# Expert sums accumulated in the output rows, and a later wait for masked scores

## The edit

Two parts. In the attention, TensorE's wait for the masked scores stood ahead of the four output products; it now stands ahead of the third, except in the first steps, where there are no output products. In the experts, `total_rows` is gone: the residual is stored to the output, and the slots accumulate there. The empty places of an expert's last slot can no longer point at spare rows; each now gets the row of a token that the expert does not serve, and adds zero to it. To find these rows VectorE builds marks and TensorE sums them (14 small products), and after the list is read back VectorE works out the row numbers in `know_rows`, which GpSimd did in three instructions before. Gather and accumulation use the same row numbers.

```diff
 # latent attention, TensorE
+                    if i == 2 and begun(o.back(-2)):
+                        pe.wait_ge(masked_ready, o.back(-2).count(TPB, TPB))
                     rows = slice(P * i, P * i + P)
                     three(psum[:, bank, :], o_hi[:, rows], o_lo[:, rows], wvo_hi[:, slot, :],
...
-                if begun(n):
+                if begun(n) and not begun(o):
                     pe.wait_ge(masked_ready, n.count(TPB, TPB))
 # experts, SyncE
-            bases = total_rows[0:TOKENS].rearrange("(b t p) n -> b p t n", b=BATCH, p=P)
+            bases = out.rearrange("b (t p) n -> b p t n", p=P)
...
-                if b == 0:
-                    sp.dma_start(total_rows[TOKENS:TOKENS + P], x_res[:, 0, :]).then_inc(base_stored, 16)
...
             sp.wait_ge(ys_added, 16 * SLOTS)
-            final = out.rearrange("b s n -> (b s) n")
-            for part in range(4):
-                part_rows = slice(part * SEQ, part * SEQ + SEQ)
-                sp.dma_start(final[part_rows], total_rows[part_rows]).then_inc(stored, 16)
-            sp.wait_ge(stored, 16 * 4)
 # GpSimd
-            pool.wait_ge(list_loaded, 16)
-            pool.tensor_copy(to_row[:], listed[:, :, 0]).then_inc(rows_known, 1)
-            pool.tensor_scalar(listed[:, :, 0], listed[:, :, 0], float(TOKENS - 1), None, ALU.min)\
-                .then_inc(rows_known, 1)
-            pool.wait_ge(rows_known, 2)
-            pool.tensor_copy(from_row[:], listed[:, :, 0]).then_inc(rows_known, 1)
-            pool.wait_ge(rows_known, 3)
+            pool.wait_ge(rows_known, 1)
...
-                pool.indirect_dma_start(total_rows, row_of(to_row[:, s:s + 1]), ys, None, compute_op=ALU.add)\
+                pool.indirect_dma_start(final, row_of(token_row[:, s:s + 1]), ys, None, compute_op=ALU.add)\
 # VectorE, in the routing, after `place`
+                for i in range(TPB):
+                    dve.wait_ge(xn_stored[i], 16 * BATCH)
+                own.inc(dve.tensor_tensor(free_rank[:], token, ahead[:, two], ALU.subtract))
+                done(dve.tensor_scalar(picked[:, two], picks[:, two], 0.5, None, ALU.is_lt))
+                done(dve.scalar_tensor_tensor(out=free_rank[:], in0=free_rank[:], scalar=1.0, in1=picked[:, two],
+                                              op0=ALU.add, op1=ALU.mult))
+                for t in range(2):
+                    dve.tensor_tensor(free_marks[:, t], free_rank[:, t, :].unsqueeze(2).broadcast_to([P, ROUTED, P]),
+                                      count_up, ALU.is_equal).then_inc(free_marked, 1)
...
+                dve.wait_ge(free_made, 1)
+                own.inc(dve.tensor_copy(free_of[:], route_bank(FREE_AT, ROUTED)))
 # VectorE, after the last block's split and ahead of the last residual adds
+            def know_rows():
+                by_expert = slot_marks.rearrange("p (e s) -> p e s", e=ROUTED)
+                by_slot = slot_marks.rearrange("p (s e) -> p s e", e=ROUTED)
+                done(dve.tensor_tensor(by_expert, slot, start[:].unsqueeze(2).broadcast_to([P, ROUTED, SLOTS]),
+                                       ALU.is_equal))
+                dve.wait_ge(list_loaded, 16)
+                own.inc(dve.tensor_scalar(is_empty, row_listed, TOKENS - 0.5, None, ALU.is_gt))
+                done(dve.tensor_tensor(by_expert, by_expert,
+                                       row_listed.unsqueeze(1).broadcast_to([P, ROUTED, SLOTS]), ALU.mult))
+                done(dve.tensor_reduce(first_of[:, 0, :], by_expert, AX.X, ALU.add))
...
+                done(dve.tensor_tensor(by_slot, started[:], first_of[:, 1:2, :].broadcast_to([P, SLOTS, ROUTED]),
+                                       ALU.mult))
+                done(dve.tensor_reduce(spare, by_slot, AX.X, ALU.add))
...
+                dve.tensor_copy(token_row[:], spare).then_inc(rows_known, 1)
...
             for _ in routing:
                 pass
+            know_rows()
             for i, bank in enumerate(SHARED_OUT):
 # TensorE, block 5 of the shared expert
+                if g == 5:
+                    pe.wait_ge(free_marked, 2)
+                    for e in range(ROUTED):
+                        for i in range(2):
+                            ins = pe.matmul(route_bank(FREE_AT + e, 1), free_marks[:, i, e, :],
+                                            table[:, K_TOKEN + i:K_TOKEN + i + 1], start=i == 0, stop=i == 1)
+                    ins.then_inc(free_made, 1)
```

More of the change, by code:

```diff
@@ L1791 @@
 K_SLOT = K_TOKEN + TILES
-K_COLS = K_SLOT + SLOTS
+K_COUNT = K_SLOT + SLOTS
+K_COLS = K_COUNT + P
 def mixture_of_experts(nc, x_res, ident, weights, gate_w, gate_b, select_b, constants, list_start, home, slot_list,
-                       total_rows, out):
+                       out):
     with ExitStack() as ctx:
@@ L1809, in mixture_of_experts @@
         SHARED_OUT = (2, 3, 4, 5)
-        PLACE_AT, COUNT_AT = TILES * EXPERTS, 2 * TILES * EXPERTS
+        PLACE_AT, COUNT_AT, FREE_AT = TILES * EXPERTS, 2 * TILES * EXPERTS, 2 * TILES * EXPERTS + EXPERTS
         raw = sb("e_raw", [P, 3, KD, D])
@@ L1868, in mixture_of_experts @@
         listed = sb("e_listed", [P, SLOTS, 2])
-        from_row = sb("e_from_row", [P, SLOTS], mybir.dt.int32)
-        to_row = sb("e_to_row", [P, SLOTS], mybir.dt.int32)
+        token_row = sb("e_token_row", [P, SLOTS], mybir.dt.int32)
+        free_of = sb("e_free_of", [P, ROUTED])
+        first_of = sb("e_first_of", [P, 2, ROUTED])
+        free_rank = sb("e_free_rank", [P, 2, ROUTED])
+        marks = rows[:].rearrange("p t n -> p (t n)")
+        free_marks = marks[:, 0:2 * ROUTED * P].rearrange("p (t e u) -> p t e u", t=2, e=ROUTED)
+        slot_marks = marks[:, 0:SLOTS * ROUTED]
+        is_empty, spare = (marks[:, SLOTS * (ROUTED + i):SLOTS * (ROUTED + i + 1)] for i in (1, 2))
         share_now = sb("e_share_now", [P, 1])
-        started = sb("e_started", [1, SLOTS, ROUTED])
+        started = sb("e_started", [P, SLOTS, ROUTED])
         turn = sb("e_turn", [1, SLOTS])
@@ L1909, in mixture_of_experts @@
         rows_known = sem("e_rows_known")
+        free_marked = sem("e_free_marked")
+        free_made = sem("e_free_made")
         shared_up = sem("e_shared_up")
@@ L1934, in mixture_of_experts @@
         ys_added = sem("e_ys_added")
-        stored = sem("e_stored")
         block = ctx.enter_context(nc.Block())
@@ L2030, in _ @@
                     load_weights(n, m)
+            sp.wait_ge(w_loaded[2], 16 * EXPERTS)
+            sp.wait_ge(base_stored, 16 * BATCH)
             sp.wait_ge(ys_added, 16 * SLOTS)
-            final = out.rearrange("b s n -> (b s) n")
-            for part in range(4):
-                part_rows = slice(part * SEQ, part * SEQ + SEQ)
-                sp.dma_start(final[part_rows], total_rows[part_rows]).then_inc(stored, 16)
-            sp.wait_ge(stored, 16 * 4)
-            sp.wait_ge(w_loaded[2], 16 * EXPERTS)
         @block.gpsimd
@@ L2065, in _ @@
             entries = entry[:].rearrange("p t c v -> p (t c) v")
+            final = out.rearrange("b s n -> (b s) n")
             pool.wait_ge(list_begun, 16)
@@ L2085, in gather @@
                     pool.wait_ge(x_turned, s)
-                pool.indirect_dma_start(xs, None, home, row_of(from_row[:, s:s + 1])).then_inc(xs_loaded, 16)
+                pool.indirect_dma_start(xs, None, home, row_of(token_row[:, s:s + 1])).then_inc(xs_loaded, 16)
             def add_rows(s):
@@ L2097, in _ @@
             gather(1)
-            pool.wait_ge(base_stored, 16 * (BATCH + 1))
+            pool.wait_ge(base_stored, 16 * BATCH)
             gather(2)
@@ L2314, in route @@
                                               op0=ALU.mult, op1=ALU.add))
+                two = slice(0, 2)
+                token = table[:, K_TOKEN:K_TOKEN + 2].unsqueeze(2).broadcast_to([P, 2, ROUTED])
+                for i in range(TPB):
[4 more added lines that the diff above has]
+                                              op0=ALU.add, op1=ALU.mult))
+                count_up = table[:, K_COUNT:K_COUNT + P].unsqueeze(1).broadcast_to([P, ROUTED, P])
+                for t in range(2):
+                    dve.tensor_tensor(free_marks[:, t], free_rank[:, t, :].unsqueeze(2).broadcast_to([P, ROUTED, P]),
+                                      count_up, ALU.is_equal).then_inc(free_marked, 1)
                 for c in range(TOP_K):
@@ L2323, in route @@
                 dve.tensor_copy(target_row[:], target[:].rearrange("p t c -> p (t c)")).then_inc(targets_ready, 1)
-                slot = table[0:1, K_SLOT:K_SLOT + SLOTS].unsqueeze(2).broadcast_to([1, SLOTS, ROUTED])
-                done(dve.tensor_tensor(started[:], slot, start[0:1, :].unsqueeze(1).broadcast_to([1, SLOTS, ROUTED]),
+                slot = table[:, K_SLOT:K_SLOT + SLOTS].unsqueeze(2).broadcast_to([P, SLOTS, ROUTED])
+                done(dve.tensor_tensor(started[:], slot, start[:].unsqueeze(1).broadcast_to([P, SLOTS, ROUTED]),
                                        ALU.is_ge))
```

(28 more changed lines are left out.)

## The computation

```python
# latent attention, 16 heads
scores = einsum('bqhd,bkhd->bhqk', qf, kf) * scale       # causal mask, softmax -> p
o = einsum('bhqk,bkhd->bqhd', p, v)
x = x + o.reshape(B, T, H * D_V) @ Wo
# mixture of experts: one shared expert, 7 routed ones, top 3 of each token
output = _expert_ffn(x, Ws1, Wsg, Ws2)
for e in range(NUM_ROUTED):
    w_e = jnp.sum(topk_probas * (topk_idxs == e), axis=-1)
    output = output + _expert_ffn(x, W1[e], Wg[e], W2[e]) * w_e[..., None]
x = x + output
```

## The kernel as it stood

| | |
|---|---|
| median of 3 runs | 2518.27 us (2514.73 to 2519.19) |
| the profiled execution, its own time | 2517.42 us |
| its span in the profile | 2515.3 us |
| mean granted TensorE clock | 0.949 |
| TensorE (PE) busy | 2202.8 us, 88% |
| VectorE (DVE) busy | 1410.5 us, 56% |
| ScalarE (ACT) busy | 1038.5 us, 41% |
| GpSimd (POOL) busy | 405.3 us, 16% |
| line 2437, the three largest groups of expert products | 187.5 + 182.9 + 182.6 us |

### Profiler output for the unedited kernel

The page is one execution under the profiler, slowest core; times in us unless marked ns, Lnnn a source line. Parts: engine busy times, 40 slices in busy tenths (PEclk is TensorE's granted clock), DMA queues, the critical chain, the costliest instruction groups (busy, mean ns, idle before and its releaser), DMA issues. The chain is left out here.

```text
span 2515.3 us, 39272 instructions
## 1 busy us (share of the span) xinstructions
PE 2202.8 (88%) x12094; PEld 1827.4 (73%) x12095; DVE 1410.5 (56%) x3122; ACT 1038.5 (41%) x2327; POOL 405.3 (16%) x491
## 2 busy tenths in 40 slices
PE   5787787489998769999999999999699899999995
PEld 4565665367776657888888888888478688788784
DVE  3645546577775557777687777777552422422421
ACT  3745738144443444444444444444421322422421
POOL 0100101243431220000000000000106122322321
PEclk8889898789999889999999999999899899999998
DMA  5131321300000001011000100000312543533434
GB/s 175 43 71 29 92 52 46 134 1 0 0 0 17 24 26 30 22 35 30 17 25 21 34 19 28 25 22 9 105 72 49 142 107 58 154 58 56 105 57 100
DMA packets 60827, 131.36 MB, mean 52 GB/s; under 512 B 16224, under 2 KB 18784, under 8 KB 57072
## 3 DMA queue, kind: packets, MB, share of 16 engines
q1 hardware_dynamic: 47088, 101.80, 13.7%
q0 software_dynamic: 13632, 28.37, 6.4%
HBM read 83.17 MB, written 27.11 MB: 44 GB/s over the span
## 5 line engine op out<-in xcount | busy, mean ns | idle before, releaser
L2437 PE MATMUL e_psum<-e_w_hi,e_xt_hi 128*128 (+1 forms) x464 | 187.5, 404 | 14.3 <-DVE e_w_lo L2356 7.2
L2437 PE MATMUL e_psum<-e_w_hi,e_xt_lo 128*128 (+1 forms) x464 | 182.9, 394 | 0.0
L2437 PE MATMUL e_psum<-e_w_lo,e_xt_hi 128*128 (+1 forms) x464 | 182.6, 393 | 0.0
L364 DVE CUSTOM_DVE_ANT_0 a_masked<-a_psum,a_mask 128x256 f32<-128x256 f32 (+3 forms) x256 | 115.0, 486 | 105.5 <-PE a_psum L476 96.3
L1509 ACT ACTIVATE d_probs<-d_probs,d_low 128x128 f32<-128x128 f32 (+3 forms) x256 | 142.3, 556 | 75.4 <-DVE d_low L1597 75.3
L1626 DVE SCALAR_TENSOR_TENSOR x_res<-d_psum,d_rinv,x_res 128x512 f32<-128x512 f32 x256 | 172.7, 737 | 1.1 <-PE d_psum L1644 1.1
L488 PE MATMUL a_psum<-ident,a_probs 128*128 128x128 f32 x640 | 97.0, 307 | 64.2 <-DVE a_probs_t L379 36.0
L309 ACT ACTIVATE a_probs<-a_masked,a_low 128x256 f32<-128x256 f32 (+3 forms) x256 | 140.4, 561 | 8.9 <-DVE a_low L364 8.9
L2415 DVE TENSOR_TENSOR e_product<-e_gated,e_psum 128x512 f32<-128x512 f32 x54 | 37.1, 687 | 186.2 <-PE e_psum L2437 186.2
L2042 POOL MEMSET e_minus_half<- 128x4 f32 x1 | 0.1, 102 | 864.9 <-POOLq L68 864.9
L488 PEld LDWEIGHTS a_psum<-ident,a_probs 128*128 128x128 f32 x640 | 83.1, 159 | 76.9 <-ACT a_probs_t L285 48.2
(11 more groups left out here) (338 smaller groups left out, 6394.1 us busy)
## 6 DMA issues: line engine op xcount, KB each, us to landing
e_raw<-d_weights_dram SPq DMA_DIRECT2D x24, 1024.0 KB, 7.1
head_raw<-c_heads_dram SPq DMA_DIRECT2D x16, 768.0 KB, 4.3
a_q_stack<-a_qk_hi SPq DMA_DIRECT2D x32, 256.0 KB, 3.7
a_xn<-b_weights_dram SPq DMA_DIRECT2D x8, 1024.0 KB, 7.2
b_raw<-b_weights_dram SPq DMA_DIRECT2D x8, 1024.0 KB, 4.9
a_q_stack<-a_qk_lo SPq DMA_DIRECT2D x16, 256.0 KB, 4.4
d_z_even<-d_z_lo SPq DMA_DIRECT2D x64, 64.0 KB, 2.0
d_z_odd<-d_z_lo SPq DMA_DIRECT2D x64, 64.0 KB, 2.0
```

The lines of the kernel that those rows point to most:

```text
L364: dve.tensor_tensor_reduce(masked[:, h % 2, o:o + w], psum[:, bank, c:c + w], mask[:, o:o + w], -(HS ** -0.5), -MASKED, ALU.add, ALU.min, ...
L2437: ins = pe.matmul(out, a, c, start=first and i == 0, stop=last and i == 2)
```

## Measured

The edit saved 0.81% of the run time.

| | before | after |
|---|---|---|
| median | 2518.73 us (4 runs, 2514.73 to 2521.19) | 2497.72 us (4 runs, 2492.89 to 2501.61) |
| ratio, 95% interval | | 0.9919 [0.9897, 0.9941] |
| the profiled execution, its own time | 2517.42 us | 2492.89 us |
| its span | 2515.3 us | 2491.1 us |
| TensorE busy | 2202.8 us | 2191.6 us |

A forecast was written before the change was run, and what follows sets the result against it. The prediction took TensorE to set the pace wherever the change acts. It summed -5 - 14.4 + 8.5 + 1 + 3 = -7 us, from 2518.3 to 2511.3 us, and predicted 2511 us, range 2503 to 2520.

The forecast's parts named there:

- 2 us net from the experts: Experts and block end: 14.4 us saved at the end, against 8.5, 1 and 3 us lost ahead of it.
- The attention's gain: Attention: wait moved behind two of four output products hides at most 8.4 us, 1.4 a wait; 5 us taken off.
- named waits for the masked scores: Attention: TensorE waits for the masked scores six times, 15.5 us in all.
- The end: End of kernel: the output copy's issues, 2.4 us, and SyncE's 12.0 us wait for it go, 14.4 us together.
- The way to the first routed product: Ahead of routed experts: `know_rows` delays the first gather, moving the first expert product from 1973.75 to about 1982, 8.5 us lost.
- the bound of 4.65: First gather: its landing takes at most the 4.65 us of the last accumulation.
- The counting products: Experts: fourteen counting products cost TensorE about 3 us, 0.11 to 0.4 us each.
- the way to slower that the prediction named: Marks delay shared expert's split 4 us, gather starts 5 us later, attention gives nothing: adds 14 us, 2525 us; slower 0.12.
- The 1 us for a lower clock after the longer idle: Ahead of routed experts: a longer idle of TensorE may leave it at its lower clock, 1 us lost.

## Review

### Why the prediction was wrong

The kernel became faster, as forecast, but by 21.0 us and not by 7: the ratio was 0.9919 [0.9897, 0.9941]. The main cause is the moved wait in the attention. Alone it brought 2513.99 us down to 2495.05 us, while the change in the experts alone gave nothing (2516.31 us, 2.3 us more; ratio 1.0011 [1.0000, 1.0022]). The prediction expected 5 us from the attention and 2 us net from the experts (14.4 less at the end, 12.5 more on the way there).

- **The attention's gain, put at 5 us and at most 8.4, was 21.8 us.** This is the step that failed. It took the 15.5 us of named waits for the masked scores as all there was, and asked how much of them two output products can cover. Two things were not in that sum, though the prediction did reckon with a lower clock behind a longer idle in the experts.
  - *The clock behind the stall.* In five steps, those in which the attention's loop comes round to a new pass, TensorE stood idle for 2.8 to 3.1 us behind its transpositions, and soon after ran at the lower of its two levels (1.2 instead of 2.4 GHz) for a while; products of 512 columns started 0.43 instead of 0.23 us apart, and the granted clock was 0.77 over the next 7.5 us. After the change these idles are 1.2 to 1.4 us and the clock stays at 1.00. A run that broke up the idle with products made twice, and saved no work, took 8.7 us off these five steps. The masked scores came 0.9 us sooner there, so some 8 us are the price of the clock, shown apart from that of the wait; 7.5 us at 0.77 five times over give 8.6 us. The Trainium skill says in "TensorE: Matmul & The Clock Gate", "What's actually happening", that the clock is throttled by default and activity releases it. The trace agrees in that the clock fell behind the idles (0.77) and stayed at 1.00 where they were broken up; that the lower level is the default no run here shows.
  - *Short waits in every step.* A run with the wait moved in the first step of each pass alone brought the attention from 831.2 to 817.0 us and left the other steps at 715.7 us (716.1 before); with the wait moved everywhere they took 707.5 us. So about 8 us came from the ordinary steps, where the first output product started 0.05 to 0.37 us later before the change. The list of TensorE's products names none of these waits, as the row of the transpositions is drawn past the end of them. The list of its weight loads, which the prediction did not use, has the longer ones: 0.33 to 0.35 us ended by the masks in six steps, and some 0.2 us without a named reason in 18 more. The Trainium skill says in "Perfetto Trace Analysis", "Tensor Engine Instruction (MATMUL, LD_WEIGHTS)", that the profiler estimates the end of a product; the trace agrees: ten transpositions are drawn 1.25 us long, while a product that follows them without a wait starts after 1.01 us.
  - What is left of the gain, 5 to 6 us (21.8 less some 8 and 8), is the part of the five named waits that the two products cover. That is near the 5 us forecast, which was a choice below the bound of 8.4 and not worked out.
- **The end, put at 14.4 us less, was 8.7 us less.** The copy's issues and the wait for it did go. But GpSimd's drain at the end of the block takes 5.69 us; it had run hidden beside the copy, and now the block waits for it. The prediction had no term for what ends behind the copy.
- **The way to the first routed product, put at 8.5 us more, was 8.0 us more** (3.3 us from the last product of the shared expert before, 11.3 after). `know_rows`, VectorE's new steps ahead of the first gather, took 4.83 us against 5 forecast, and the gather released TensorE after 3.33 us, inside the bound of 4.65.
- **The counting products, fourteen small ones that TensorE makes for the row numbers, put at 3 us, took about 3.1 us.** From the attention's last residual add to the last shared product the kernel after needs 189.3 us against 186.0, and 186.0 with the change in the experts alone; the granted clock of that stretch was 0.92, 0.93 and 0.94, so how much longer the products alone make it is not shown. VectorE's marks held it up by no more than these 3 us, if at all, and the way to slower that the prediction named did not come about.
- **The 1 us for a lower clock after the longer idle** cannot be told apart: the routed stage took 518.3 us before and 518.4 us after, and 520.8 us with the attention's part alone, where the idle is as before.

Two misses partly cancelled: the end gave 5.7 us less than forecast, the attention 16.8 us more.

Why VectorE is late at a new pass of the loop is not shown. In that step of the kernel before it stands still for 2.28 and 1.11 us with nothing that its rows name as the reason:

```profile
1245.52 0.69 DVE L1587 TENSOR_TENSOR d_o_lo<-d_psum,d_o_hi 128x512 fp32r<-128x512 f32 x1 [2.28 <-issue]
...
1247.87 0.56 DVE L1597 CUSTOM_DVE_ANT_0 d_probs<-d_psum,d_mask 128x384 f32<-128x384 f32 x1 [1.11 <-issue]
```

The five long steps have the same two stops, of 2.3 to 2.6 and 1.1 to 1.2 us. The DMA queues show one thing beside them: three transfers of the kind "instruction" from 1243 to 1249 us, 2.4 us apart, and three at each of the five returns, against none from 1231 to 1237 us, in the step before, and single ones elsewhere in the pass:

```profile
q14 instruction: 3, 0.02, 1.4%
```

So fetching instructions at the loop's return may be the reason, but the rows do not say which engine the transfers serve, and a loop without the return was not tried.

### What to carry to other kernels

A stall of TensorE is worth more than its own length where the granted clock falls behind it: look at the clock of the microseconds after the stall before pricing a change that shortens it, and if the wait cannot be moved, work that breaks up the idle may pay even when it is thrown away. The list of waits of TensorE's products holds only idles that outlast the drawn end of the product before, so read the list of its weight loads too, and compare start times over many steps. Before taking a last transfer off the end, look at what the other queues do beside it, since the next longest of them becomes the end.

### What the runs showed of the hardware

- All five idles of 2.8 to 3.1 us in the loop of the kernel before, each behind ten transpositions, were followed by a stretch at half clock, and so were the five of 2.8 to 3.3 us with the experts' part alone. None of the idles of 1.1 to 1.5 us in their place, in the kernel after and in the three other runs, was. The passes are alike, so these are hardly independent cases.
- GpSimd's drain at the end of the experts' block took 5.69 us in all six kernels; at the end of three blocks before it, it took 0.4 to 0.8 us.
- A product of one column in plain 32-bit floats was carried out as two instructions, 28 for 14 products, at about 0.11 us each.
